# First context rows loaded ahead of the eight tables, and two key subtractions moved from GpSimd to VectorE

## The edit

The four loads of batch 0's context rows are issued before the eight table loads instead of behind them. Of batch 0's four key subtractions GpSimd keeps chunks 0 and 2; VectorE does chunks 1 and 3, right after the low part of the first queries, and counts them on a semaphore of its own. The scores and the row loads wait on the semaphore of their chunk. GpSimd waits for the tables at slot 4 instead of ahead of slot 0.

```diff
+        def keys_split(b, c):
+            if b == 0:
+                return S["ct_split_dve" if c % 2 else "ct_split"], c // 2 + 1
+            return S["ct_split"], CH * b + c + 1 - CH // 2
...
             def load_c(i):
                 b, c = i // CH, i % CH
-                sp.wait_ge(S["ct_split"], i + 1)
+                sp.wait_ge(*keys_split(b, c))
...
             sp.dma_start(wk_rows[:, 4:H, :], by_head(wk_t)[:, 4:H, :]).then_inc(S["ld_wqk_rest"], 16)
+            for c in range(CH):
+                load_c(c)
             sp.dma_start(wsm[:], w_small).then_inc(S["ld_rest"], 16)
...
             sp.dma_start(lid[:], leaf_ids.partition_broadcast(P)).then_inc(S["ld_rest"], 16)
-            for c in range(CH):
-                load_c(c)
...
             def scores(n, c):
                 if h == 0:
-                    pe.wait_ge(S["ct_split"], CH * b + c + 1)
+                    pe.wait_ge(*keys_split(b, c))
...
             tt(q_lo[:, 0, :], ps_m[:, 2 * P:4 * P], q_hi[:, 0, :].bitcast(F32), ALU.subtract).then_inc(S["q0_ready"], 1)
+            for c in range(1, CH, 2):
+                dve.wait_ge(S["ct_hi_ready"], c + 1)
+                o = slice(512 * c, 512 * (c + 1))
+                tt(ct_lo[:, o], stage[:, c, :], ct_hi[:, o].bitcast(F32), ALU.subtract).then_inc(S["ct_split_dve"], 1)
...
-            for c in range(CH):
+            for c in range(0, CH, 2):
                 split_ct(c)
             pool.wait_ge(S["var_ready"], 2)
             root(1, B - 1, var[:, 1:B]).then_inc(S["rstd_ready"], 1)
-            pool.wait_ge(S["ld_rest"], 16 * 8)
             for s in range(SLOTS):
+                if s == 4:
+                    pool.wait_ge(S["ld_rest"], 16 * 8)
```

More of the change, by code:

```diff
@@ L329, in program @@
             ld_x ld_x_rest ld_ident ld_wqk ld_wqk_next warm_ready ld_st0 ld_st1 ld_st2 ld_st3 ld_wv ld_wo ld_rest got_up0 got_up1 got_up2
-            got_up3 got_down0 got_down1 got_down2 got_down3 ct_hi_ready c_hi_ready stored
+            got_up3 got_down0 got_down1 got_down2 got_down3 ct_hi_ready c_hi_ready ct_split_dve stored
             var_ready rstd_ready eg_plus gate_ready xn_ready xnt_done xnt_ready ld_wqk_rest wqk_done wqk_ready
```

## The computation

```python
def cross(query, ctx, w_q, w_k, w_v, w_o):        # query (4,128,128), ctx (4,2048,128)
    q = heads(query @ w_q); k = heads(ctx @ w_k); v = heads(ctx @ w_v)     # 16 heads of 64
    attn = softmax(einsum('bhqd,bhkd->bhqk', q, k) / 8)
    return merge(einsum('bhqk,bhkd->bhqd', attn, v)) @ w_o
x = x + cross(layernorm(x), ctx, ...)
x = x + retention(layernorm(x), ...)
x = x + routed_ffn(layernorm(x), ...)
```

## The kernel as it stood

| | us |
|---|---|
| median of 3 runs (lowest, highest) | 668.21 (666.9, 668.83) |
| profiled execution, its own time | 667.87 |
| its span | 666.0 |
| TensorE busy in the span | 617.3 (93%) |
| VectorE, ScalarE, GpSimd busy | 452.2, 391.7, 269.5 |
| TensorE busy in 15 to 20, 20 to 25, 25 to 30, 30 to 35 us | 4.04, 4.08, 4.12, 3.38 (of 5.00 each) |
| TensorE busy in 35 to 40, 40 to 45 us | 5.00, 5.00 |

### Its profile

How to read it: one execution, slowest core, us unless ns; L and a number is a source line. 1 busy time by engine, 2 the same in 40 slices (tenths; PEclk the granted TensorE clock), 3 DMA queues, 4 the chain that set the end, 5 groups by cost and what they waited for, 6 DMA issues and landing times.

```text
span 666.0 us, 10952 instructions
## 1 busy us (share of the span) xinstructions
PE 617.3 (93%) x4214; PEld 537.9 (81%) x4217; DVE 452.2 (68%) x800; ACT 391.7 (59%) x834; POOL 269.5 (40%) x259
## 2 busy tenths in 40 slices
PE   8899999999999999898999999899999999887486
PEld 4688888999998989787989889678989898774475
DVE  2566656778766777776777776786777777754644
ACT  3765556576655555668564855867556855730254
POOL 3210001131111106895252347886161439845632
PEclk9999999999999999999999999999999999998599
DMA  9810000020100007140030027120120035203903
GB/s 200 226 34 1 1 0 1 1 64 19 47 1 1 1 1 274 52 131 0 1 132 1 1 76 317 38 95 1 25 108 1 1 107 223 67 2 131 386 7 138
DMA packets 21403, 48.54 MB, mean 73 GB/s; under 512 B 1509, under 2 KB 14697, under 8 KB 17257
## 3 DMA queue, kind: packets, MB, share of 16 engines
q0 software_dynamic: 4608, 34.74, 13.9%
q1 hardware_dynamic: 16168, 12.85, 7.2%
q10 hardware_dynamic: 576, 0.26, 0.1%
HBM read 47.59 MB, written 0.26 MB: 72 GB/s over the span
## 4 chain that ended last, share of the span: by engine, by line
PE 64%; POOL 12%; DVE 10%; ACT 6%; DMA 3%; SPq 2%; issue 2%; POOLq 0%; DVEq 0%; ACTq 0%
PE ps_s L442 22%; PE ps_av L442 20%; PE ps_ring L710 13%; POOL leaf L1502 4%; PE ps_ring L442 4%; PE ps_m L442 4%; DVE pt_lo L1133 2%; POOL leaf L1506 2%; DVE chunk_max L1353 2%; ACT prob L1048 2%; ACT pt_hi L979 2%; POOL ct_lo L1471 2%; DVE hid L1194 1%; DMA stage<-ctx_rows_dram 1%; DMA leaf<-down_f_dram,idx 1%
## 5 line engine op out<-in xcount | busy, mean ns | idle before, releaser
L979 ACT CAST pt_hi<-ps_ring 128x512 fp32r<-128x512 f32 x256 | 144.4, 590 | 147.2 <-PE ps_ring L710 146.9
L1133 DVE TENSOR_TENSOR pt_lo<-ps_ring,pt_hi 128x512 fp32r<-128x512 f32 x256 | 170.0, 686 | 65.3 <-ACT pt_hi L979 65.3
L1048 ACT ACTIVATE prob<-ps_s,neg_max 128x1024 f32<-128x1024 f32 x128 | 141.7, 1114 | 27.9 <-DVE neg_max L1436 27.7
L710 PE MATMUL ps_ring<-ident,prob 128*128 128x128 f32 x1024 | 145.0, 274 | 12.9 <-DVE q_lo L1133 4.9
L1353 DVE TENSOR_REDUCE chunk_max<-ps_s 128x1 f32<-128x1024 f32 x128 | 150.5, 1215 | 4.1 <-PE ps_s L442 3.9
L442 PE MATMUL ps_av<-pt_hi,c_hi 128*128 128x256 f32 x512 | 151.2, 295 | 0.0
L710 PEld LDWEIGHTS ps_ring<-ident,prob 128*128 128x128 f32 x1024 | 116.8, 140 | 40.1 <-issue 19.7
L442 PE MATMUL ps_av<-pt_lo,c_hi 128*128 128x256 f32 x512 | 144.7, 283 | 0.0
L442 PE MATMUL ps_av<-pt_hi,c_lo 128*128 128x256 f32 x512 | 144.6, 283 | 0.0
L442 PE MATMUL ps_s<-ct_hi,q_hi 128*128 128x512 f32 x256 | 112.6, 440 | 3.1 <-ACT prob L1048 2.4
L442 PE MATMUL ps_s<-ct_hi,q_lo 128*128 128x512 f32 x256 | 101.8, 398 | 0.0
(11 more groups left out here) (277 smaller groups left out, 754.1 us busy)
## 6 DMA issues: line engine op xcount, KB each, us to landing
stage<-ctx_t_dram SPq DMA_DIRECT2D x16, 256.0 KB, 3.1
stage<-ctx_rows_dram SPq DMA_DIRECT2D x16, 256.0 KB, 3.2
leaf<-w_v_dram SPq DMA_DIRECT2D x1, 512.0 KB, 7.8
leaf<-w_o_dram SPq DMA_DIRECT2D x1, 512.0 KB, 10.0
dec<-decay_dram SPq DMA_DIRECT2D x1, 512.0 KB
nw<-node_w_dram SPq DMA_DIRECT2D x1, 510.0 KB
wsm<-w_small_dram SPq DMA_DIRECT2D x1, 448.0 KB
leaf<-wq_t_dram SPq DMA_DIRECT2D x1, 384.0 KB, 10.9
```

The source lines that it names most:

```text
L710: last = nc.tensor.transpose(o[:, i * P:(i + 1) * P], prob[:, n % 2, k:k + P], ident[:])
L979: nc.scalar.copy(pt_hi[:, pp, row:row + KPC, P * (n % 2):P * (n % 2 + 1)], ps_ring[:, i % 2, :].rearrange("p (k q) -> p k q", k=KPC)).then ...
L1048: nc.scalar.activation(prob[:, n % 2, 1024 * e:1024 * (e + 1)], ps_s[:, 1024 * e:1024 * (e + 1)], ACT.Exp, bias=neg_max[:, n:n + 1], accum ...
L1133: return nc.vector.tensor_tensor(o, a, b_, op)
```

## Measured

The kernel needs nearly the same time, 0.27% less.

The kernel with the change takes 665.76 us (median of 20 runs, 664.07 to 668.77); the kernel before, timed beside it, 667.75 us (20 runs, 666.01 to 670.96). The ratio is 0.9973, with a 95% interval of 0.9961 to 0.9985: a gain of about 1.8 us, between 1.0 and 2.6 us (the medians differ by 2.0 us).

A forecast was written before the change was run, and what follows sets the result against it. TensorE, busy 93% of the span, was taken to set the end, with only its opening waits to win. 0.7 us for the row wait plus 0.1 us for the subtractions made 0.8 us: 667.4 us, range 666.0 to 668.9 us.

The forecast's parts named there:

- ScalarE's wait for rows: Slot 2, first row cast at 27.04 us: the 1.57 us wait goes, but TensorE's transposes come only about 0.7 us earlier.
- what is won in the opening is kept: From 35 us on TensorE runs almost without a gap and everything follows it, so time won earlier lasts to the end.
- the moved subtractions: First scores, second key chunk: next to nothing, some 0.1 us, since TensorE itself limits the scores and VectorE was idle.
- the way to slower: Row packets right behind the last key weights delay those; landing 3 us later gives about 670.5 us; slower, chance 0.08.

## Afterwards

### Why the prediction was wrong

**The main cause.** The change gains because ScalarE no longer waits for the context rows, and it gained more than forecast because that wait, and with it the gain, is larger in executions in which TensorE opens faster than in the one from which it was priced. In the kernel before, ScalarE stands in slot 2 (the stage of the third head's scores) until the context rows land, at 26 to 27 us in the four traced executions of it (26.13 to 27.04 us). This wait is 0.88 to 2.78 us long and sets when the third head's exponentials begin: 30.89 to 33.29 us. They begin 4.76 us behind the first cast of rows whether TensorE opened fast or slowly (in one execution 6.37 us, behind a fall of the clock). With the change no trace shows the wait. Moving the casts of these rows to the next slot, with the load order as before, took only the wait away and gave 1.2 us (ratio 0.9982, interval 0.9967 to 0.9997); the whole change gave 1.8 us in the first comparison (0.9973, 0.9961 to 0.9985) and 2.2 us in a second (0.9967, 0.9948 to 0.9985). What is won there is kept to the end of the attention: in all eleven traces of these kernels the last exponentials of the last head begin 541.3 to 541.8 us behind the third head's first.

**Right: which wait it was.** The prediction said that ScalarE's wait for rows would go and that a start like the profiled one would gain 0.7 us in slot 2 and not the full 1.57 us, because the next copy on ScalarE waits for a product on TensorE. The trace after gives 0.82 us at 34 us, with a start at the same pace. It also said that what is won in the opening is kept while TensorE sets the pace: the lead is 0.82 us at 34 us and 1.09 us at 601 us.

**Wrong: the size, taken from one execution.** The forecast of 0.8 us was 0.7 us for this wait and 0.1 us for the moved subtractions. The term of 0.7 us priced the wait as one trace shows it. In that trace TensorE ran the first scores at half rate: its 512-column matmuls begin 0.43 us apart until 13.6 us. In other executions of the same kernel they begin 0.23 us apart from the first score on, and the first exponentials come at 14.65 and 14.83 us instead of 16.00 us. The rows come no earlier for that: SyncE issued them behind the tables, at 18.48 and 17.12 us there, and they landed at 26.92 and 26.13 us. So the wait grows to 2.78 and 1.84 us and takes back all of the early start in the one and most of it in the other; exponentials of the third head begin at 33.29 and 30.89 us. Without the wait the early start is kept: 28.59 us with the change, 29.58 us where only the row casts were moved to the next slot. A start at half rate gains 0.2 to 0.8 us from the change (31.25 and 31.80 us, and 31.13 us where the kernel before was ended behind the attention, against 30.98 us), a start at full rate 2.3 us or more where the other loads come in time (30.89 and 33.29 us against 28.59 us, the one such trace of the change). Where they did not, in the kernel with the change ended behind the attention (the later blocks of the last batch left out), whose third key chunk and last key weights came 1.64 and 1.25 us late for TensorE, the third head's exponentials began at 31.38 us and little of the early start was left. The gain of 1.8 us lies between the two. Four of the eleven traces opened at half rate; how often each start occurs was not counted beyond them, and so it is not shown that the mix of starts adds up to 1.8 us. The Trainium skill, page "TensorE: Matmul & The Clock Gate", Part 1, says that the moment at which TensorE's clock rises differs from run to run of one kernel; the traces agree, with a rise, read from the spacing of the matmuls, at 13.6 to 14.0 us in some and before 7 us in others.

That the rows were late is for the most part a matter of when they were issued. In the profiled execution before, SyncE's queue was busy issuing the eight tables from 11.83 to 18.00 us and issued the rows from 18.04 us; with the change it issued them from 12.23 us. Their median time from issue to landing differed less, 9.0 and 7.7 us. The Trainium skill, page "DMA: Bandwidth & Descriptors", section "Queues, rings and completion order", says that each DMA engine takes the descriptors of a ring in order; no run here tells that order apart from the time of issue.

**Wrong: that the moved subtractions give next to nothing.** The prediction put 0.1 us on them and argued that TensorE itself limits the first scores. That holds at half rate: first exponentials at 16.10 us with the change and 16.00 us before. At full rate GpSimd limits them: its subtraction of 1.27 us per chunk makes TensorE wait 0.26 to 0.58 us ahead of each later chunk, and the first exponentials come at 14.65 to 14.83 us in four traces with all four subtractions on GpSimd, but at 13.73 us in one with two on VectorE. Counted from the first score that is 5.51 us against 6.18 to 6.43 us, 0.7 to 0.9 us less, if the key chunks themselves are there (in two other traces with two on VectorE late chunks made the first exponentials come at 14.43 and 15.09 us). With the loads in the old order this gave no gain that could be measured (ratio 1.0005, 0.9989 to 1.0021, in whose trace the wait for rows is 3.51 us). With the rows ahead and the subtractions left on GpSimd the kernel gained 1.0 us (0.9985, 0.9964 to 1.0006). That this is less than the whole change fits the traces, but the intervals overlap, so by time it is not shown.

**Not borne out: the way to slower.** The prediction feared that the small row packets would delay the last key weights, and put 670.5 us on a landing 3 us later. This did not come with the change: the weights took 12.1 us to land in its trace and 12.8 us before. The price was too high as well: before, they landed at 20.75 us and TensorE took them up at 21.85 us, so a landing 3 us later would have left it standing for 1.9 us, while 670.5 us is 3.1 us above the forecast. TensorE did wait for them in other executions, 1.47 us with the rows still behind the tables, and 1.25 us with the rows ahead, in the kernel ended behind the attention; it is part of the scatter under both orders. The second of these waits and the lower clock behind it made the third head's exponentials 1.4 us later (9.84 us behind the second head's instead of 8.44 us).

**Why the profiled pair shows nothing.** Its lead of 1.09 us at 601 us is gone at 608 us, because the granted clock fell to 0.50 at 601 us in the one and at 604 us in the other. From the start of the last exponentials to the end the kernel before took 92.5, 92.7, 92.9 and 94.1 us in its four traces and the kernel with the change 93.8 and 93.6 us, a scatter of 1.6 us, so one pair of executions cannot show a gain of this size in its spans. The two kernels ended behind the attention differed by 0.5 us in their medians of five runs, with overlapping spreads (594.26 to 595.83 and 592.03 to 594.9), so whether the tail takes or adds a share of the typical gain stays open.

### What to carry to other kernels

A wait for a load is not a fixed price: its length is the landing time less the time at which the engines arrive, and if the arrival scatters, the load takes back what an early one won. Price it from several executions, or ask what the stage would do if it arrived earlier; the wait of 1.57 us in one trace here was 0.88, 1.84 and 2.78 us in three others. And two edits that each look idle can depend on one another: a faster producer ahead of a late load gained nothing here that could be measured while the load stayed where it was.

### What the runs showed of the hardware

- The pace of TensorE's opening differed between executions of one program: the first scores began 0.43 us or 0.23 us apart. In the stretches at 0.43 us the granted-clock record reads 1.00, though warm-up matmuls of 512 columns also begin 0.43 us apart in the tail, where the record reads 0.50; so in the opening the spacing of the matmuls, and not the record, tells the clock.
- One idle stretch of 1.94 us on TensorE was followed by about 6 us at a granted clock of 0.50; idle stretches of 0.74, 1.00 and 1.21 us at the same place, in other executions, were not. Ahead of the last key weights idle stretches of 1.47 and 1.25 us were followed by some 3 us at 0.50, while one of 1.64 us ahead of the third key chunk was not; the length of one idle stretch alone did not tell.
